# A selective scan that reads its decays from PSUM, with one low-rank product in place of three

### What is the reference?

```python
x_dbl = xs @ W_x                      # 512 inner features -> 64 + 16 + 16
dt_r, Bm, Cm = x_dbl[..., :64], x_dbl[..., 64:80], x_dbl[..., 80:]
dt = softplus(dt_r @ W_dt + b_dt)     # [token, 512]
A = -exp(A_log)                       # [512, 16 states]
dA = exp(dt * A)                      # decay of each feature, state and token
dBx = dt * Bm * xs                    # input of each feature, state and token
h = dA_t * h + dBx_t                  # along the tokens
y = sum over the 16 states of h * C_t
y = (y + xs * D) * silu(res)
out = y @ W_out
```

### What was edited?

The decays go to PSUM: ScalarE writes each feature tile's decays (512 tokens) to one of two banks, and VectorE scans one tile at a time, four scans to a state, with the decays from the bank and the inputs from SBUF. ScalarE writes decay `k` when scan `k - 2` has read its bank; before, it wrote a half of `m_dA` when the scan of that half for the state before was over. The buffer `m_dA` goes. The two banks come out of the ring for products, which has four instead of six.

One product with 96 weight columns (`low`) gives the rows of the step size, B and C; before there were one with 64 columns (`dtr`), one with 16 for B (`bc`), and 16 small products for C with tokens on partitions (`CT`). C's columns now come from four transposes of the copied rows of B and C, at half-step 16 instead of 21.

```diff
+RING_A = 2
-        m_dA = sb("m_dA", [P, NB, L])
-        pt = Products(sem, "pt", bank[0:6],
+        pt = Products(sem, "pt", bank[0:4],
-        ph = Products(sem, "ph", bank[6:8],
+        ph = Products(sem, "ph", bank[4:6],
+        decay_bank = bank[8 - RING_A:]
...
             def scan(seq, n, q):
-                at = (seq * N + n) * 2
-                rows = slice(q * HALF, (q + 1) * HALF)
-                dve.wait_ge(dA_done, at + q + 1)
-                dve.wait_ge(dBx_done, at + q + 1)
-                h, a, b = (v[:, rows, :].rearrange("p j t -> p (j t)") for v in (m_h[n % 2], m_dA, m_dBx))
-                nc.vector.tensor_tensor_scan(h, a, b, 0.0, ALU.mult, ALU.add).then_inc(scanned, 1)
+                dve.wait_ge(dBx_done, (seq * N + n) * 2 + q + 1)
+                for j in range(q * HALF, (q + 1) * HALF):
+                    k = n * NB + j
+                    dve.wait_ge(dA_done, seq * N * NB + k + 1)
+                    nc.vector.tensor_tensor_scan(m_h[n % 2][:, j, :], decay_bank[k % RING_A][:, :], m_dBx[:, j, :], 0.0,
+                                                 ALU.mult, ALU.add).then_inc(scanned, 1)
...
-            def decays(seq, r, n, q, first):
-                if not first:
-                    act.wait_ge(scanned, (seq * N + n - 1) * 2 + q + 1)
+            def decay(seq, r, k, first):
+                if k >= RING_A:
+                    act.wait_ge(scanned, seq * N * NB + k - RING_A + 1)
+                elif not first:
+                    before = max(v for v in range(N * NB) if v % RING_A == k)
+                    act.wait_ge(scanned, (seq - 1) * N * NB + before + 1)
+                n, j = k // NB, k % NB
                 if n == 0:
-                    act.wait_ge(dt_done, 2 * seq + q + 1)
-                for j in range(q * HALF, (q + 1) * HALF):
-                    last = nc.scalar.activation(m_dA[:, j, 1:], m_dt[r][:, j, 1:], ACT.Exp, scale=A[:, j, n:n + 1])
-                last.then_inc(dA_done, 1)
+                    act.wait_ge(dt_done, 2 * seq + j // HALF + 1)
+                nc.scalar.activation(decay_bank[k % RING_A][:, :], m_dt[r][:, j, :], ACT.Exp, scale=A[:, j, n:n + 1])\
+                    .then_inc(dA_done, 1)
...
                 for n in range(N):
                     for q in range(2):
-                        if n + 1 < N:
-                            if s:
-                                decays(t - 2, r, n + 1, q, False)
-                        elif b:
-                            decays(t - 1, 1 - r, 0, q, not s)
                         at = 2 * n + q
+                        if s:
+                            for k in range(2 * at + RING_A, min(2 * at + RING_A + 2, N * NB)):
+                                decay(t - 2, r, k, False)
+                        if b and at == 2 * N - 1:
+                            for k in range(RING_A):
+                                decay(t - 1, 1 - r, k, not s)
...
-            def weights_C(t, r):
+            def weights_C(t):
+                pt.wait_read(pe, t, "low")
                 pe.wait_ge(pt.free("CT"), pt.before(t, "CT"))
+                pe.sem_inc(passed, 1)
                 for i in range(NT):
-                    for j in range(NB):
-                        last = nc.tensor.matmul(pt.psum("CT")[:, i * N:(i + 1) * N],
-                                                m_xs[r][:, j, i * P:(i + 1) * P], x_w[:, j, RK + N:RK + 2 * N],
-                                                start=(j == 0), stop=(j == NB - 1))
+                    last = nc.tensor.transpose(pt.psum("CT")[:, i * 2 * N:(i + 1) * 2 * N],
+                                               bc_rows[:, i * P:(i + 1) * P], ident[0:2 * N, 0:2 * N])
                 last.then_inc(pt.ready, 1)
...
                     if at == 14:
-                        run(b, ("dtr",), low_rank, t, 1 - r, "dtr", RK, 0)
+                        run(b, ("low",), low_rank, t, 1 - r, "low", RK + 2 * N, 0)
                     if at == 16:
-                        run(b, ("bc",), low_rank, t, 1 - r, "bc", N, RK)
+                        run(b, ("CT",), weights_C, t)
-                    if at == 21:
-                        run(b, ("CT",), weights_C, t, 1 - r)
```

More of the change, by code:

```diff
@@ L791, in mixtures_and_scan @@
         parts_rest = m_xc[64:64 + 2 * E0, NB - 1, TAPS - 1:]
-        b_rows = m_xc[0:N, 0, TAPS - 1:]
+        bc_rows = m_xc[0:2 * N, 0, TAPS - 1:]
         m_xs = [sb(f"m_xs{r}", [P, NB, L]) for r in range(2)]
@@ L796, in mixtures_and_scan @@
         dtx = sb("dtx", [P, NB, L])
-        m_dA = sb("m_dA", [P, NB, L])
-        picks_f = m_dA[64:64 + 3 * E0, 0:2, :].rearrange("p a (b n) -> p (a b) n", n=P)
         m_dBx = sb("m_dBx", [P, NB, L])
+        picks_f = m_dBx[64:64 + 3 * E0, 0:2, :].rearrange("p a (b n) -> p (a b) n", n=P)
         m_h = [sb(f"m_h{r}", [P, NB, L]) for r in range(2)]
@@ L826, in mixtures_and_scan @@
                          ("g", 5), ("up", 5), ("fT", 1), ("g", 6), ("up", 6), ("comb", 0),
-                         ("dtr",), ("comb", 1), ("logits", 1), ("g", 7), ("up", 7), ("comb", 2),
-                         ("bc",), ("comb", 3), ("ranks",), ("g", 8), ("up", 8), ("comb", 4), ("dt", 0), ("comb", 5),
-                         ("g", 9), ("up", 9), ("dt", 1), ("comb", 6), ("comb", 7), ("dt", 2), ("CT",), ("dt", 3)]
+                         ("low",), ("comb", 1), ("logits", 1), ("g", 7), ("up", 7), ("comb", 2),
+                         ("CT",), ("comb", 3), ("ranks",), ("g", 8), ("up", 8), ("comb", 4), ("dt", 0), ("comb", 5),
+                         ("g", 9), ("up", 9), ("dt", 1), ("comb", 6), ("comb", 7), ("dt", 2), ("dt", 3)]
                       + [("down", i) for i in range(NT)]
@@ L874, in mixtures_and_scan @@
         dt_done = sem("dt_done")
-        dA_zero = sem("dA_zero")
+        dtr_copied = sem("dtr_copied")
         dtx_done = sem("dtx_done")
@@ L992, in store_b @@
             def store_b(seq, r):
-                pt.wait_read(sp, seq + 1, "bc")
+                pt.wait_read(sp, seq + 1, "low")
                 sp.sem_inc(passed, 1)
-                sp.dma_start(b_dram[r, :, :], b_rows).then_inc(b_stored, 16)
+                sp.dma_start(b_dram[r, :, :], bc_rows[0:N, :]).then_inc(b_stored, 16)
             def load_b(seq, r, n, first):
@@ L1019, in turn @@
                             next_gate_up(t, j)
-                    if b and n == 9:
+                    if b and n == 8:
                         store_b(t - 1, 1 - r)
@@ L1057, in _ @@
             pool.wait_ge(pick_set, 2)
-            nc.gpsimd.memset(m_dA[:, :, 0:1], 0.0).then_inc(dA_zero, 1)
             def rstd(n, seq):
@@ L1095, in inputs @@
                 if not first:
-                    pool.wait_ge(scanned, (seq * N + n - 1) * 2 + q + 1)
+                    pool.wait_ge(scanned, (seq * N + n - 1) * NB + (q + 1) * HALF)
                 part = slice(q * HALF, (q + 1) * HALF)
@@ L1485, in _ @@
             act.wait_ge(pad_set, 1)
-            act.wait_ge(dA_zero, 1)
             def normalise(n, seq):
@@ L1522, in round_comb, with copy_low @@
                 nc.scalar.copy(parts, pt.psum("combT")[0:3 * E0, :]).then_inc(comb_high, 1)
[L1524 to L1530, removed]
+            def copy_low(seq):
+                act.wait_ge(pt.ready, pt.done(seq + 1, "low"))
+                nc.scalar.copy(m_dtr, pt.psum("low")[0:RK, :]).then_inc(dtr_copied, 1)
+                act.wait_ge(dtr_copied, seq + 1)
+                nc.scalar.copy(bc_rows, pt.psum("low")[RK:RK + 2 * N, :]).then_inc(pt.free("low"), 1)
             def copy_CT(seq, r):
                 act.wait_ge(pt.ready, pt.done(seq + 1, "CT"))
-                nc.scalar.copy(m_CT[r][:, :, :], pt.psum("CT")[:, 0:NT * N].rearrange("p (i n) -> p i n", n=N))\
-                    .then_inc(pt.free("CT"), 1)
+                turned = pt.psum("CT")[:, 0:NT * 2 * N].rearrange("p (i n) -> p i n", n=2 * N)
+                nc.scalar.copy(m_CT[r][:, :, :], turned[:, :, N:2 * N]).then_inc(pt.free("CT"), 1)
             def softplus_in(seq, r, j, turned):
@@ L1621, in scan_inputs @@
                     if at == 14:
-                        copy_dtr(t - 1)
-                    if at == 16:
-                        copy_bc(t - 1)
+                        copy_low(t - 1)
+                    if at == 17:
+                        if d:
+                            ph.wait_read(act, t - 3, "h", N - 1, NT - 1)
+                        copy_CT(t - 1, 1 - r)
                     for j in {18: (0,), 19: (1,), 20: (2,), 22: (3,)}.get(at, ()):
@@ L1630, in scan_inputs @@
                         softplus_lin(t - 1, 0, d)
-                    if at == 21:
-                        if d:
-                            ph.wait_read(act, t - 3, "h", N - 1, NT - 1)
-                        copy_CT(t - 1, 1 - r)
                     if at == 22:
@@ L1778, in step_size @@
                 if j == 0:
-                    pt.wait_read(pe, t, "dtr")
+                    pt.wait_read(pe, t, "low")
```

(2 more changed lines are left out.)

### What does the profiler show before the change?

How to read it: one execution, slowest core, us unless ns; L and a number is a source line. 1 busy time by engine, 2 the same in 40 slices (tenths; PEclk the granted TensorE clock), 3 DMA queues, 4 the chain that set the end, 5 groups by cost and what they waited for, 6 DMA issues and landing times. The chain is left out here.

```text
span 4948.7 us, 67398 instructions
## 1 busy us (share of the span) xinstructions
PE 4056.2 (82%) x21812; PEld 2789.7 (56%) x21812; DVE 3465.2 (70%) x4554; ACT 2544.4 (51%) x3413; POOL 2441.5 (49%) x1345
## 2 busy tenths in 40 slices
PE   3999999778888888888788888888888765559998
PEld 2776666454455555555455555555555443448887
DVE  4444444323999999999999999899999998811111
ACT  1777677413656556546556465465565533222222
POOL 1000000001466575575665765756756657558776
PEclk7999999888898988989888989898889866679999
DMA  2355556741111111111221111112112111048886
GB/s 88 100 158 169 164 168 188 233 131 50 45 62 62 51 57 51 68 52 52 67 60 52 63 60 53 50 52 71 54 53 63 39 30 37 22 149 219 219 222 170
DMA packets 320472, 464.36 MB, mean 94 GB/s; under 512 B 32521, under 2 KB 200714, under 8 KB 309754
## 3 DMA queue, kind: packets, MB, share of 16 engines
q1 hardware_dynamic: 278458, 340.21, 22.8%
q0 software_dynamic: 41664, 119.73, 9.1%
HBM read 364.39 MB, written 106.73 MB: 95 GB/s over the span
## 5 line engine op out<-in xcount | busy, mean ns | idle before, releaser
L1098 POOL TENSOR_TENSOR m_dBx<-dtx,m_B 128x1024 f32<-128x1024 f32 x512 | 1221.2, 2389 | 1075.1 <-DVE m_h L1360 1068.7
L1360 DVE TENSOR_TENSOR_SCAN m_h<-m_dA,m_dBx 128x1024 f32<-128x1024 f32 x512 | 1473.4, 2878 | 79.2 <-POOL m_dBx L1098 78.5
L1571 ACT ACTIVATE m_dA<-m_dt,A 128x511 f32<-128x511 f32 x1024 | 682.4, 714 | 1264.6 <-DVE m_h L1360 1263.3
L1808 PE MATMUL bank<-ident,m_h 128*128 128x128 f32 x4096 | 678.2, 312 | 516.1 <-DVE m_acc L1372 475.7
L1808 PEld LDWEIGHTS bank<-ident,m_h 128*128 128x128 f32 x4096 | 534.0, 160 | 758.9 <-DVE m_acc L1372 307.6
L1372 DVE SCALAR_TENSOR_TENSOR m_acc<-bank,m_CT,m_acc 128x512 f32<-128x512 f32 x960 | 664.0, 732 | 76.1 <-PE bank L1808 75.7
L1702 PE MATMUL bank<-f_xT,gu_w 128*128 128x512 f32 x1280 | 656.6, 662 | 3.4 <-issue 2.5
L1702 PEld LDWEIGHTS bank<-f_xT,gu_w 128*128 128x128 f32 x1280 | 264.6, 218 | 291.3 <-issue 291.3
L1051 POOL MEMSET half<- 128x4 f32 x1 | 0.1, 101 | 838.4 <-issue 838.4
L595 PE MATMUL t_bank<-t_T,t_V 128*16 128x128 f32 (+3 forms) x6144 | 397.7, 279 | 0.0
L2167 DVE TENSOR_TENSOR e_y_sum<-e_bank,e_w 128x512 f32<-128x512 f32 x71 | 49.1, 692 | 451.7 <-PE e_bank L2228 451.7
(11 more groups left out here) (222 smaller groups left out, 6309.7 us busy)
## 6 DMA issues: line engine op xcount, KB each, us to landing
m_B<-b_rows SPq DMA_DIRECT2D x256, 256.0 KB, 3.3
t_T<-pad_coefficients SPq DMA_DIRECT2D x192, 304.0 KB, 3.6
gu_w<-in_gu_w SPq DMA_DIRECT2D x160, 256.0 KB, 3.8
convolved<-t_result SPq DMA_DIRECT2D x96, 256.0 KB, 2.4
t_conv<-convolved SPq DMA_DIRECT2D x96, 256.0 KB, 3.9
gated<-t_gated SPq DMA_DIRECT2D x96, 256.0 KB, 3.6
f_h<-gated SPq DMA_DIRECT2D x16, 1536.0 KB, 8.5
out<-f_x SPq DMA_DIRECT2D x32, 512.0 KB, 4.5
```

Source lines behind the costliest of these rows:

```text
L1098: nc.gpsimd.tensor_tensor(m_dBx[:, part, :], dtx[:, part, :], m_B[:, n % 2, :].unsqueeze(1).to_broadcast([P, HALF, L]), ALU.mult)\
L1360: nc.vector.tensor_tensor_scan(h, a, b, 0.0, ALU.mult, ALU.add).then_inc(scanned, 1)
L1571: last = nc.scalar.activation(m_dA[:, j, 1:], m_dt[r][:, j, 1:], ACT.Exp, scale=A[:, j, n:n + 1])
L1808: last = nc.tensor.transpose(ph.psum("h", n, i)[:, j * P:(j + 1) * P], m_h[n % 2][:, j, i * P:(i + 1) * P], ident[:, :])
```

### How fast was the old version?

| what | value |
|---|---|
| time, median of 3 runs | 4948.42 us (4945.64 to 4952.44) |
| profiled execution, its own time | 4951.37 us |
| its span in the profile | 4948.7 us |
| busy TensorE (PE) / VectorE (DVE) | 4056.2 / 3465.2 us |
| busy ScalarE (ACT) / GpSimd (POOL) | 2544.4 / 2441.5 us |

### What happened to the run time?

The kernel now needs 3.3% less time.

| what | time |
|---|---|
| kernel before, median of 4 runs beside it | 4949.95 us (4945.64 to 4952.44) |
| changed kernel, median of 4 runs | 4785.69 us (4783.89 to 4787.46) |
| ratio, with its 95% interval | 0.9669 (0.9654 to 0.9683) |

A forecast was written before the change was run, and what follows sets the result against it. VectorE was taken to set the pace in the changed stage (183.87 us busy of 200). Its scans were to lose 220 us, 60% kept, about 130 us, giving 4820 us, 8 in 10 between 4720 and 4915.

The forecast's parts named there:

- VectorE sets the pace and its scans are stretched by GpSimd: Stage 1240 to 4330 us: VectorE busy 183.87 of 200 us; scan 2.26 us with GpSimd idle, 4.36 us beside its input-forming.
- A pair of scans falls to 2.45 us, 220 us in all: VectorE's scans: 1.23 us per 512 elements, 2.45 us a pair, saving 0.43 us in each of 512 pairs, 220 us.
- the 0.1 us of fixed cost: VectorE's scan of 512: about 0.1 us added to half of 2.26 us, giving 1.23 us.
- TensorE loses the old C products and the separate B product, about 8 us a pass: TensorE, each pass: old C product about 5 us less, B product about 3 us less; four small transposes come back.
- About 60% of the scans' saving is kept, as TensorE ends the wait in half-steps with gate, up or down products: Half-steps with gate, up or down products: TensorE has as much work as VectorE; about 130 of 220 us kept.
- Four product banks and two decay banks hold the engines in lockstep: Shorter rings: TensorE waits for readers in the same half-step; ScalarE leads by one half-step instead of two.
- The strongest way to end slower: Shorter rings' lockstep costs 0.6 us in each of 512 half-steps, 307 us against 220 gained: 5035 us; slower given 0.14.
- 4820 us: Whole changed kernel: predicted time 4820 us, 8 in 10 between 4720 and 4915 us; faster given 0.81.

### Why the prediction held, and which sizes it missed

The main cause is that the scan stopped taking turns with GpSimd. With everything else of the change in place, and only the decay buffers moved from PSUM to SBUF, the kernel took 4987.84 us against 4785.69 us, 202 us more, and its scans 1579.6 us of VectorE against 1193.2 us. The shortest scan was 1189 ns in both; the tail moved, the longest taking 5375 against 1226 ns. With the decays in SBUF and nearly all of GpSimd's input products cut, the mean scan fell from 1582 to 1285 ns.

The steps from the kernel before to the changed one add up as follows, each by a run that added one part. The size of a step belongs to this order: the product comes to 16 us here and to 106 us as the last step.

| part added | time, us | step, us |
|---|---|---|
| kernel before | 4950.44 | |
| product of 96 columns, C by transposes | 4934.31 | -16.1 |
| scan tile by tile from two SBUF buffers | 4966.38 | +32.1 |
| four product banks instead of six | 4987.84 | +21.5 |
| the two decay buffers in PSUM | 4785.69 | -202.2 |

Step by step:

- *VectorE sets the pace and its scans are stretched by GpSimd.* Right: the scans lost their tail when the decays left SBUF, and most of it when GpSimd's input products were cut; cutting TensorE's work alone, by 99 us, brought only 16 us.
- *A pair of scans falls to 2.45 us, 220 us in all.* Right in mechanism, short in size: 1193.2 us over 512 pairs is 2.33 us a pair, and 1473.4 - 1193.2 is 280 us. The mis-sized term is the 0.1 us of fixed cost added to each scan. A scan of 512 had a mean of 1.207 us, 0.08 us over half of 2.26, and the second scan of a pair starts 0.08 us before the first one's record ends, so cutting a scan in two cost 0.07 us a pair and not 0.2.
- *TensorE loses the old C products and the separate B product, about 8 us a pass.* Right: over 16 passes the products of C (84.8 us) and B (57.7 us) went, the product of 96 columns took 59.2 us where that of 64 took 59.8, and the transposes came back with 7.0 us, 8.5 us a pass. TensorE's whole busy time fell from 4056.2 to 3927.7 us.
- *About 60% of the scans' saving is kept, as TensorE ends the wait in half-steps with gate, up or down products.* The share came out near (164 of 280 us is 59%), but in part by luck. The engine was right: the accumulations' wait for TensorE rose from 76.1 to 211.3 us. The place was mostly not. Sorted by half-step in the two traces, about 24 of the 135 us came behind gate, up and down products; 56 us came behind the products with `o_w` at the start of a pass, where there had been no wait, and 34 us at those with `y_w` and `in_w` (half-steps 5 and 6). And the relief of TensorE had no term of its own in the sum, yet it mattered: with the decays in PSUM and the old low-rank products put back, the kernel took 4891.73 us, so the product is worth 106 us once the scans are quick, while alone it brought 16 us. Without it 59 us would have been left, 21% of the scans' saving.
- *Four product banks and two decay banks hold the engines in lockstep.* Seen, but largely wrong as a cost. TensorE did wait for readers: ahead of the products from 48 rows of `combT` it stood 62.6 us, 53.5 of it for ScalarE, against 1.0 us in the kernel before, and with the decays in SBUF six banks brought 62.5 us back to 1.0. But two more product banks took only 21 us off the time with the decays in SBUF, and 1 us when GpSimd's inputs were cut as well, and all scans together waited 40.7 us for decays. The strongest way to end slower, 0.6 us in every half-step, didn't come.
- *4820 us.* Measured 4785.69, within the range; 34 us of difference, with 60 us more taken off the scans than was forecast.

One place of the wait that remains, in the changed kernel's timeline at the down products:

```profile
3042.76 5.99 PE L1703 MATMUL bank<-down_w,f_h 128*128 128x256 f32 x20
...
3044.11 2.33 DVE L1360 TENSOR_TENSOR_SCAN m_h<-bank,m_dBx 128x512 f32<-128x512 f32 x2
...
3048.59 1.04 PE L1809 MATMUL bank<-ident,m_h 128*128 128x128 f32 x8
...
3049.32 1.41 DVE L1373 SCALAR_TENSOR_TENSOR m_acc<-bank,m_CT,m_acc 128x512 f32<-128x512 f32 x2 [2.87 <-PE bank L1809]
...
3049.46 4.48 PE L1703 MATMUL bank<-down_w,f_h 128*128 128x256 f32 x20
```

TensorE works through 5.99 us of down products before it turns the next states; VectorE's scans are over at 3046.44, and it stands 2.87 us. About half of that goes with TensorE's clock: the next 20 records of the same products take 4.48 us, at a granted clock of 1.00 (2.4 GHz), while the clock was 0.50 (1.2 GHz) from 3033.8 to 3045, after TensorE had stood idle 3.48 us for ScalarE's `f_act`. This place isn't new: in a pass of the kernel before (at 2720 us), the first two blocks of down products took 6.42 and 4.48 us, and the wait at this half-step, 23, was 52.6 us in all; it is 44.0 us now. TensorE is busy for 83% of the stretch 1700 to 3700 us, and still sets the end of such half-steps, because its work is uneven over them and it can't run ahead of the states.

The 106 us that the product of 96 columns is worth show as waits, too. With the old products put back, VectorE waited 94 us longer for turned states, 88 of them at half-steps 22 and 23, right behind the old C products, one block of 6.84 us at a granted clock of 0.50. How much of it is the amount of C's work, how much its place in one block, and how much the clock wasn't parted by a run.

### To carry to other kernels

When one instruction's times spread widely (2255 to 7015 ns here), lay them against the other engine's rows in the timeline before its mean is taken as its price: a VectorE instruction with two SBUF operands beside a busy GpSimd paid by taking turns here, and one operand in PSUM ended that, even at the cost of cutting each instruction in two. A relief of the second busiest engine can look nearly worthless (16 us) until the first is relieved (106 us), so such parts are to be measured together and not only one by one.

### What did the runs show of the hardware that was not expected?

- Some small GpSimd instructions had paid most for their size. The addition on 4 elements a partition (`f_shifted`) had a mean of 1905 ns in the kernel before and 223 ns in the changed one; the token scatters, indirect DMAs that GpSimd issues, went from 1737 to 1052 ns, the step-size products from 4222 to 2360 ns. GpSimd's busy time fell by 317 us (2441.5 to 2124.3) without a line of its arithmetic changed.
- Cutting scans in two with both operands in SBUF made the turns worse: 1579.7 us in 1024 scans of 512, against 1469.9 us in 512 scans of 1024, both with the product of 96 columns and six product banks. Undisturbed, a pair took 2.33 us and one scan of 1024 took 2.26 us, so by these numbers an estimated 36 of the 110 us are the price of cutting.
- From 512 to 1024 elements the shortest scan goes from 1189 to 2255 ns, 2.08 ns an element. That of 512 is 1189 ns whether the decays lie in PSUM or in SBUF; 1024 was run in SBUF alone.
